# Column-layout pick masks in a two-layer graph kernel: row scans give only each row's reach, TensorE counts block 0

## The diff under test

- `in_adj_cols`, a copy of adj in another layout (columns on partitions), is a new input, and is loaded straight into `picked`; a row's picks are no longer turned by TensorE nor stored by ScalarE.
- Of the rows of blocks 1 to 7 VectorE still makes the two scans and the padding (`scan`); `sum_signs` on ScalarE takes the sum of the signs of the counts. TensorE spreads the result over all partitions (`turn_reach`), ScalarE turns it into a byte mask for each chunk of 512 columns (`near_rows`), and VectorE ands it onto the adjacency (`pick`). The padding is turned by TensorE (`turn_pads`) and put in by `pad_rows`.
- For block 0, TensorE counts along the columns with triangles of ones (`count_tile`), and ScalarE makes the masks from the counts (`near_first`).
- `sum_picks` takes 512 columns in one matmul instead of 256 (128 in block 0 and part of block 1), contiguous instead of every fourth byte.
- The remainders `h_lo` of the features are subtracted by GpSimd instead of VectorE.
- Rows are numbered (b e p) instead of (b p e); the dummy matmuls ahead of the first block are gone.

```diff
+            def sum_picks(b, c):           # PE
+                pe.wait_ge(picks_ready, NB * b + c + 1)
+                if c == 0:
+                    pe.wait_ge(padded, b + 1)
+                if first and b >= 1:
                     pe.wait_ge(hid_lo, b)
...
+                            nc.tensor.matmul(agg[:, d, :], half[:, c * E + e, d * P:(d + 1) * P],
+                                             picked8[:, b % 2, c * E + e, :],
...
+            def turn_reach(b):             # PE
+                pe.wait_ge(summed, E * b)
+                pe.wait_ge(padded, b + 1)
...
+            def near_rows(b, c):           # ACT
+                g = b * NB + c
+                act.wait_ge(reach_turned, b)
+                act.wait_ge(picks_ready, g - 1)
+                nc.scalar.activation(near[:, g % 2, 0:2, :], far, ACT.Relu, scale=-256.0 / (PICK * PICK_BYTE),
+                                     bias=reach[:, 2 * c:2 * c + 1])
+                nc.scalar.activation(near[:, g % 2, 2:4, :], far, ACT.Relu, ...).then_inc(near_ready, 1)
+            def sum_signs(k):              # ACT
+                    act.wait_ge(counted, k + 1)
+                        nc.scalar.activation(past[k % 2], past[k % 2], ACT.Sign,
+                                             accum_out=spread[:, k % E:k % E + 1]).then_inc(summed, 1)
+            def pick(b, c):                # DVE
+                dve.wait_ge(near_ready, g + 1)
+                tiles = picked32[:, b % 2, c * E:(c + 1) * E, :]
+                nc.vector.tensor_tensor(tiles, tiles, near32[:, g % 2], ALU.bitwise_and).then_inc(picks_ready, 1)
+            def pad_rows(b):               # DVE
+                dve.wait_ge(pads_turned, b)
...
             # PE, blocks 2 to 7
+                sum_picks(b, 0); sum_picks(b, 1)
                 up_all(b - 1)
+                sum_picks(b, 2); sum_picks(b, 3)
                 down(b - 1)
+                turn_pads(b + 1)
+                sum_picks(b, 4)
+                turn_reach(b + 1)
+                sum_picks(b, 5); sum_picks(b, 6)
                 turn_h2(b - 1)
+                sum_picks(b, 7)
                 add_self(b); project_q(b - 1); project_v(b - 1)
             # DVE, blocks 2 to 7
+                hid_low(b - 1); q_low(b - 2); v_low(b - 2)
+                pick(b, 4); scan_all(4 * b + 2); pick(b, 5); pick(b, 6)
+                scan_all(4 * b + 3); pick(b, 7); scan_all(4 * b + 4)
+                add_residual(b - 1); pad_rows(b + 1); scale_h(b - 1)
+                pick(b + 1, 0); pick(b + 1, 1); h_low(b - 1)
+                scan_all(4 * b + 5); pick(b + 1, 2); pick(b + 1, 3)
             # ACT, blocks 2 to 7
+                near_rows(b, 4); near_rows(b, 5); [relu(b - 1, c) for c in range(HC)]
+                sum_signs(4 * b + 2); near_rows(b, 6); near_rows(b, 7)
+                sum_signs(4 * b + 3); sum_signs(4 * b + 4)
                 std_h(b - 1); store_x1(b - 1); relu_h(b - 1)
+                near_rows(b + 1, 0); near_rows(b + 1, 1)
                 h_high(b - 1); load_xres(b)
+                near_rows(b + 1, 2); sum_signs(4 * b + 5)
                 hid_high(b); q_high(b - 1); v_high(b - 1)
+                near_rows(b + 1, 3)
                 store_q(b - 1)
```

More of the change, by code:

```diff
@@ L28 @@
 P = 128
-REGION = 145856
+REGION = 145824
 N = 4096
@@ L49 @@
 LN = 4
-ROWS = 5
-MOVES = 16
-TURNED_ON_PE = (0, 1, 2, 3)
+ROWS = 3
+FAR = 2.0 ** 13
 NMASK = 4
[L56 to L66, removed]
+FIRST = (1, 2, 3, 4, 5, 6, 7, 0)
 class Order:
@@ L110, in two_layers @@
         ident16 = sb("ident16", [P, P], F16)
+        step = sb("step", [P, 1], F16)
         ones = sb("ones", [P, P], F32)
@@ L167, in two_layers @@
         nbias = carve([LN + 1, E], F32, 4)
+        at_end = at[0]
+        at[0] = hid_at
+        upto = carve([P], F16, 2)
+        after = carve([P], F16, 2)
+        every = carve([P], F16, 2)
+        first_counts = carve([BLK], F32, 4)
+        first_pad = carve([BLK], U8, 1)
+        reach_i = carve([NB * 2 + 2], I32, 4)
+        at[0] = at_end
         x_in = [kT[c // LN][:].rearrange("p c n -> p (c n)").bitcast(F32).rearrange(
@@ L244, in _ @@
         def _(sp):
[L245 to L278, removed]
+            def load_rows(k):
+                if k >= ROWS:
+                    sp.wait_ge(counted, k - ROWS + 1)
+                sp.dma_start(rows[:, k % ROWS, :], adj_v[1 + k // E, :, k % E, :]).then_inc(rows_loaded[k % ROWS], 16)
@@ L284, in _ @@
             load_x(4)
             load_x(5)
-            load_rows(0, 2)
+            load_cols(0, 4)
+            load_rows(1)
+            load_cols(0, 5)
             load_x(6)
             load_x(7)
-            load_rows(0, 3)
-            load_rows(1, 0)
+            load_cols(0, 6)
+            load_cols(0, 7)
+            load_rows(2)
+            for c in range(NB):
+                load_cols(1, c)
             sp.dma_start(b1_col, b1.rearrange("(c p) -> p c", p=P),
@@ L294, in _ @@
             sp.dma_start(x1, x_v[0]).then_inc(xres_loaded, 16)
+            for k in range(3, 7):
+                load_rows(k)
             def load_q(i):
@@ L312, in store_out @@
                 sp.dma_start(out_v[i], out_sb).then_inc(out_stored, 16)
[L314 to L319, removed]
+            for b in range(1, NB):
+                if b < NB - 1:
+                    sp.wait_ge(agg_done, b)
+                    for c in range(NB):
+                        load_cols(b + 1, c)
+                for k in range(7 if b == 1 else 4 * b + 5, min(4 * b + 9, (NB - 1) * E)):
+                    load_rows(k)
+            sp.wait_ge(picks_ready, NB * NB)
             load_q(0)
@@ L359, in post @@
                                             ALU.subtract).then_inc(act_lo, 1)
+            for i in range(NB):
+                pool.wait_ge(h_hi_ready, i + 1)
+                c = FIRST[i]
+                nc.gpsimd.tensor_tensor(h_lo[:, c * E:(c + 1) * E, :], h_f[i % LN],
+                                        h_hi[:, c * E:(c + 1) * E, :], ALU.subtract).then_inc(h_ready, 1)
             pool.wait_ge(b_loaded, 32)
@@ L376, in _ @@
             nc.vector.memset(eps_col[:], EPS).then_inc(dve_consts, 1)
[L377 to L383, removed]
+            for c in count:
+                order.mark(nc.vector.memset(c[:, 1:2], -float(PICK)))
+            dve.wait_ge(place_ready, 3)
+            nc.vector.tensor_scalar(reach[:, 0:2 * NB + 1], reach_i[:, 0:2 * NB + 1], 256.0, 1.0, ALU.mult,
+                                    ALU.add).then_inc(reach_ready, 1)
@@ L384, in piece, with scan @@
+            order.mark(nc.vector.tensor_copy(reach[:, 2 * NB + 1:], reach_i[:, 2 * NB + 1:]))
+            def scan(k, n):
+                buf, before = past[k % 2], -float(PICK)
+                byte = rows[:, k % ROWS, :].rearrange("p (w t) -> p w t", t=2)
                 half = PAIRS // 2
                 if n == 0:
-                    dve.wait_ge(adj_loaded[m % ROWS], 16 * (m // ROWS + 1))
-                    if b > 0 or q > 0:
-                        dve.wait_ge(picks_ready, E * b + q)
@@ L401, in piece @@
                     order.wait()
[L402 to L420, removed]
@@ new lines, in scan_all @@
+            def scan_all(k):
+                if k < (NB - 1) * E:
+                    for n in range(3):
+                        scan(k, n)
+            def pick(b, c):
+                g = b * NB + c
+                dve.wait_ge(near_ready, g + 1)
+                dve.wait_ge(cols_loaded[b % 2][c], 16 * (b // 2 + 1))
+                if b == 0 and c == NB - 1:
+                    dve.wait_ge(total_ready, 1)
+                elif b == 0:
+                    dve.wait_ge(tile_counted, (c + 1) * E + 2)
+                tiles = picked32[:, b % 2, c * E:(c + 1) * E, :]
+                nc.vector.tensor_tensor(tiles, tiles, near32[:, g % 2], ALU.bitwise_and).then_inc(picks_ready, 1)
@@ L467, in ln0_b @@
                 scale(c % LN, 2).then_inc(ln0_scale, 1)
-            pieces(0, 2)
             ln0_a(0)
-            pieces(2, 4)
+            scan(0, 0)
             ln0_b(0)
+            pick(0, 0)
             ln0_a(2)
-            pieces(4, 5)
+            pick(0, 1)
+            scan(0, 1)
+            scan(0, 2)
             ln0_b(2)
-            pieces(5, 6)
-            split_h(0)
-            pieces(6, 8)
+            pick(0, 2)
             ln0_a(4)
-            pieces(8, 9)
+            scan_all(1)
+            pick(0, 3)
             ln0_b(4)
-            split_h(2)
+            pick(0, 4)
             ln0_a(6)
-            pieces(9, 10)
+            scan_all(2)
+            pick(0, 5)
             ln0_b(6)
-            pieces(10, 11)
-            split_h(4)
-            pieces(11, 14)
-            split_h(6)
-            pieces(14, 18)
+            pick(0, 6)
+            scan_all(3)
+            pick(0, 7)
+            pad_first()
+            pad_rows(1)
             def hid_low(b):
@@ L532, in w_low @@
```

(229 more changed lines are left out.)

221 lines of the change are left out of this document (104 added, 117 removed).

## What the kernel has to compute

```python
h = max(layernorm(x), 0)                       # x: 4096 x 256
# layer 0: each row takes the 16 first picks of its row of adj (top_k of a 0/1 row:
# its first 16 ones; where a row has fewer, its lowest columns that hold 0 fill up)
_, idx = top_k(adj.astype(f32), 16)
hidden = h + sum(h[idx], axis=1) / 16
x = x + relu(hidden @ W1 + b1) @ W2 + b2
# layer 1: attention masked by adj.T
h = max(layernorm(x), 0)
q, k, v = h @ Wq.T, h @ Wk.T, h @ Wv.T
scores = where(adj.T, q @ k.T, -1e30)
out = x + where(adj.T, softmax(scores, axis=1), 0) @ v
```

## The kernel as it stood

| what | value |
|---|---|
| time, median of 3 runs | 1172.7 us (1169.93 to 1177.51) |
| the profiled execution: its time, its span | 1172.59 us, 1170.8 us |
| PE / PEld busy | 1108.1 us (95%) / 804.5 us (69%) |
| DVE / ACT / POOL busy | 931.4 (80%) / 560.2 (48%) / 355.8 (30%) us |
| mean granted clock of TensorE | 0.98 |
| HBM read / written | 52.30 / 12.58 MB |

### Its profile

The page is one execution under the profiler, slowest core; times in us unless marked ns, Lnnn a source line. Parts: engine busy times, 40 slices in busy tenths (PEclk is TensorE's granted clock), DMA queues, the critical chain, the costliest instruction groups (busy, mean ns, idle before and its releaser), DMA issues.

```text
span 1170.8 us, 22388 instructions
## 1 busy us (share of the span) xinstructions
PE 1108.1 (95%) x8412; PEld 804.5 (69%) x8412; DVE 931.4 (80%) x1012; ACT 560.2 (48%) x586; POOL 355.8 (30%) x179
## 2 busy tenths in 40 slices
PE   4687899999999998989999999999999999999988
PEld 4585778878788784536666666666666666666677
DVE  6979596978869723799889889889879889889880
ACT  4723243443434324436554655655554555555474
POOL 0003020120201202005433443533443444444465
PEclk8798999999999999999999999999999999999999
DMA  9111212212222102221001201102102002001010
GB/s 334 40 55 36 71 57 90 73 61 77 80 74 90 38 23 69 72 65 33 20 27 37 68 22 47 61 18 65 43 27 72 27 27 72 27 27 63 0 37 18
DMA packets 48802, 65.61 MB, mean 56 GB/s; under 512 B 3056, under 2 KB 37232, under 8 KB 48752
## 3 DMA queue, kind: packets, MB, share of 16 engines
q1 hardware_dynamic: 10032, 34.22, 8.7%
q10 hardware_dynamic: 38720, 30.68, 8.2%
HBM read 52.30 MB, written 12.58 MB: 55 GB/s over the span
## 4 chain that ended last, share of the span: by engine, by line
issue 67%; POOL 21%; PE 5%; DVE 4%; ACT 1%; POOLq 1%; DMA 0%; ACTq 0%; DVEq 0%
POOL region L370 17%; POOL region L358 3%; POOL region L355 2%; PE ps L954 2%; PE ps L1147 1%; PE ps L1149 1%; PE ps L1148 1%; DVE region L430 1%; DVE region L437 1%; DVE region L393 1%; DVE region L389 1%; ACT v_lo L707 0%; ACT region L719 0%; DMA region<-in_adj 0%; ACTq L804 0%
## 5 line engine op out<-in xcount | busy, mean ns | idle before, releaser
L370 POOL TENSOR_TENSOR region<-region 128x1024 f16<-128x1024 f32 x128 | 291.9, 2281 | 403.9 <-ACT region L891 403.8
L1147 PE MATMUL ps<-v_hi,region 128*128 (+1 forms) x1024 | 279.7, 273 | 4.2 <-ACT region L903 4.2
L1149 PE MATMUL ps<-v_hi,region 128*128 (+1 forms) x1024 | 279.4, 273 | 0.0
L1148 PE MATMUL ps<-v_lo,region 128*128 (+1 forms) x1024 | 278.7, 272 | 0.0
L1132 PE MATMUL ps<-region,kT_hi 128*128 (+1 forms) x1024 | 265.2, 380 | 9.5 <-DVE region L579 5.1
L890 ACT ACTIVATE region<-region 128x1024 f16 (+1 forms) x128 | 135.2, 1056 | 290.2 <-DVE region L615 282.6
L954 PE MATMUL ps<-region 128*128 128x256 fp8e4 (+1 forms) x2336 | 241.4, 263 | 27.5 <-DVE region L430 24.0
L954 PEld LDWEIGHTS ps<-region 128*128 128x128 f16 x2336 | 208.3, 99 | 56.4 <-DVE region L430 25.5
L579 DVE SCALAR_TENSOR_TENSOR region<-region,ps 128x512 f32 (+2 forms) x256 | 168.2, 680 | 50.5 <-PE ps L1132 47.1
L593 DVE TENSOR_TENSOR region<-region 128x1024 f32<-128x1024 f32 x112 | 187.3, 1672 | 19.7 <-DVE region L579 15.1
L1132 PEld LDWEIGHTS ps<-region,kT_hi 128*128 (+1 forms) x1024 | 100.0, 98 | 113.6 <-issue 13.2
(11 more groups left out here) (91 smaller groups left out, 925.5 us busy)
## 6 DMA issues: line engine op xcount, KB each, us to landing
region<-in_adj SPq DMA_DIRECT2D x32, 512.0 KB, 3.9
region<-in_adj ACTq DMA_DIRECT2D x64, 256.0 KB, 3.1
x_scratch<-region ACTq DMA_DIRECT2D x8, 512.0 KB, 2.9
q_scratch<-region ACTq DMA_DIRECT2D x8, 512.0 KB, 2.7
region<-q_scratch SPq DMA_DIRECT2D x8, 512.0 KB, 4.6
region<-x_scratch SPq DMA_DIRECT2D x8, 512.0 KB, 4.3
out<-region SPq DMA_DIRECT2D x8, 512.0 KB, 2.6
region<-in_x ACTq DMA_DIRECT2D x7, 512.0 KB, 3.4
```

What stands on the lines that cost most here:

```text
L370: nc.gpsimd.tensor_tensor(p_lo[:, slot], p_f[:, slot % 2], p_hi[:, slot], ALU.subtract).then_inc(p_ready, 1)
L1147: nc.tensor.matmul(acc[:, e, 0:D + 1], hi, v_hi[:, tile, 0:D + 1], start=first, stop=False)
L1148: nc.tensor.matmul(acc[:, e, 0:D], hi, v_lo[:, tile, :], start=False, stop=False)
L1149: last = nc.tensor.matmul(acc[:, e, 0:D + 1], lo, v_hi[:, tile, 0:D + 1], start=False, stop=final)
```

## Forecast, written ahead of the run

TensorE bounds the first stage, but the list order puts the other engines on its path: 48 + 4 - 3 + 13 + 5 - 20 = +47 us, predicting 1220 us, range 1180 to 1258.

## Measured

The kernel now needs 7.2% more time.

The changed kernel takes 1258.24 us (median of 4 runs, 1253.86 to 1259.24) against 1172.4 us: 1.0719 times as long, 95% interval 1.0675 to 1.0763. The profiled execution's span is 1256.2 us, 85.4 us more than before (1170.8 us).

A forecast was written before the change was run, and what follows sets the result against it.

The forecast's parts named there:

- two holes of about 7 us in TensorE: First stage, each steady block: TensorE idles some 7 us before `turn_reach` and about 7 us before the next block's sums.
- TensorE's own work: First stage: four turns of 0.9 us gone, about 0.9 us of small turns added; about 3 us a block less.
- Sums of 512 contiguous columns: TensorE's sums: 128 of 512 columns at 0.22 us cost about the same as 256 of 256 columns, 28 us a block.
- The start: Before the first block's sums are read out: without four tiles of scans and turns it gains about 20 us.
- The lower clock: TensorE in the first stage: the lower clock that broken work shows (0.84) may cost 5 us more.
- Blocks 2 to 5: Steady blocks of the first stage: each loses 12 us to TensorE's waits, 48 us in the sum.
- The mask passes: Masks for a block's rows: two 1024-element passes take 2.05 us, estimated from the 1.02 us copy.
- Block 1: First stage, block 1: loses about 13 us.
- block 6: First stage, block 6: loses some 4 us.
- block 7: First stage, block 7: gains 3 us.
- the attention: The stage after the last block's sums: stays as it is.
- The strongest way to a faster kernel: Shorter waits, TensorE full, 3 us a block and 20 us of start remain: about 1133 us; faster by over 1% 0.12.

## Looking back

### Why the direction was right and the size too small

The forecast was 1220 us, 1180 to 1258; the 1258.2 us measured stand at its upper end.

**The main cause of the 86 us: the order in which VectorE and ScalarE work off their lists makes TensorE wait, twice in a block.** The prediction followed one block through the three lists and found two holes of about 7 us in TensorE, one where the sums' result is read out only behind a scan, a sum of signs and a mask of the next block, one where the padding stands behind a scan, the residual and the norm; the trace shows 8.5 and 4.6 us. Of the 8.5 us, 1.9 are a term that the forecast did not have: half of the scan in that hole took 4.26 us instead of 2.35, because GpSimd's addition for the residual was running when it started. A block takes 64.0 us (61 forecast, 49.3 before). This is shown and not only argued: with nothing but the order of the two lists changed from block 2 on, all work and TensorE's list the same, the kernel took 1191.9 us instead of 1258.2, a block 48.7 us. Undoing the two holes one at a time gave 1222.7 us (the read-out moved ahead) and 1240.4 us (the padding moved ahead); that is 36 and 18 us less.

**TensorE's own work: right.** The prediction took 3 us a block off. With the holes closed a block is 48.7 us, of which about 2 us are small waits of TensorE, against 49.3 us before, when TensorE was busy all the time; so its own work is 2 to 3 us less. Sums of 512 contiguous columns go at the same pace per column as sums of 256 columns taken at every fourth byte: 7.07 us for 32, or 0.22 us each, against 14.27 us for 128, or 0.11.

**The start: the step that failed.** The prediction had the start 20 us shorter, because four tiles' scans, subtractions and turns fall away; what replaces them, the count of block 0 on TensorE and its masks on ScalarE, it put at nothing, without a reason. The start was 17 us longer: the first read-out of the sums begins at 101.4 us instead of 84.4. The count goes tile by tile between TensorE and ScalarE: 93 matmuls of 512 columns, and 32 mask passes that take 21.1 us, beside 16.4 us in which ScalarE waits for the next count (7.9 of them while TensorE makes sums that stand ahead of it). TensorE in turn waits 26.8 us for masks, 24.7 of them in four places where ScalarE first normalizes features. The lower clock is in it too: six counts and 16 sums took 6.8, 6.4 and 6.6 us behind three of these waits (granted clock 0.68 to 0.73), and 4.8 us where no such wait stood ahead of them (1.00). Five more us of the 17 are order again: the sums of block 0 end at about 94.9 us, but ScalarE makes a mask of block 1 ahead of reading them, and VectorE waits for a second mask and ands both; with the read-out put ahead of these masks it began 1.2 us after the sums' end instead of 6.5.

That this chain sets the start is shown in part. Doubling ScalarE's passes moved the read-out by 10.2 us, while 7 us of the 18 added went into its waits for TensorE: the chain runs through both engines. GpSimd's remainders are not in it: with them back on VectorE the kernel took 1258.9 us and the read-out stayed at 101.2. What the norm's place in ScalarE's list and the dummy matmuls that the change took out are worth was not tried.

The term of the sum that was mis-sized is this one: -20 forecast, +17 measured, 37 of the 38 us by which the forecast fell short. The errors of the other terms nearly cancel, which is luck. The prediction had priced the start by what falls away and did not follow ScalarE's list there, as it had for the steady block.

**The other terms.** Blocks 2 to 5 were to lose 12 us each and lost 14 to 15. The lower clock was to cost 5 us in all beside that; it is within the 14 to 15, and cost more: behind the two holes of a block, 32 sums took 7.9 to 9.7 us instead of 7.07, which makes 2.5, 4.1, 3.7 and 2.7 us in the four blocks, 13 together. The mask passes were priced by a copy of 1.02 us and take 1.10 to 1.17. The Trainium skill, "ScalarE: Activation LUTs", section "What ACT_TABLE_LOAD costs", gives an activation whose bias is a pointer per partition 280 ns and 0.833 ns for each element, which makes 1.13 us for 1024 as an estimate from that page; the trace agrees with 1.10 to 1.17. Block 1 was to lose 13 us and lost 5 (why was not looked for), block 6 lost 5 (4 forecast), block 7 gained 2 (3 forecast), and the attention took 2.1 us more.

**The strongest way to a faster kernel, named as TensorE staying full, did not come.** Closing the holes by order alone, in the first two blocks as well, gives 1180.2 us, still 1.0055 times the kernel before (1.0035 to 1.0074). What is left over it is mostly the start: the first read-out at 96.5 us against 84.4; from there to the last read-out the kernel is 7 us faster than before. Whether block 0's count can be cheaper than its scans was not tried.

### What to carry to other kernels

When work moves from a full engine to ones with room, walk through one steady round of each engine's list, item by item with durations from the rows, and ask of whatever the full engine waits for what stands ahead of it that it does not need. Spare busy time says nothing about that: VectorE and ScalarE were busy for about half of a window in the changed kernel, and TensorE waited for them. Read-outs of accumulators and whatever frees a buffer belong ahead of the next round's preparation. Do the same for the start, and price what comes in as well as what falls away: here a count handed from one engine to the other tile by tile brought 16.4 us of waiting on ScalarE beside 21.1 us of mask passes.

### What the runs showed of the hardware

GpSimd and VectorE held one another up whole instructions at a time. In the changed kernel's timeline, VectorE's sum of 128x8 elements, which takes 0.17 us at 11.34 us, with GpSimd idle, lasts exactly as long as GpSimd's subtraction that started with it, and a scan of 2.35 us takes 4.21 when it starts in the next one:

```profile
19.04 2.13 POOL L378 TENSOR_TENSOR region<-v_lo,region 128x1024 f16<-128x1024 f32 x1 [15.68 <-ACT region L774]
19.05 2.14 DVE L476 TENSOR_TENSOR region<-region 128x8 f32<-128x8 f32 x1
...
22.09 2.29 POOL L378 TENSOR_TENSOR region<-v_lo,region 128x1024 f16<-128x1024 f32 x1 [0.92 <-ACT region L774]
22.31 4.21 DVE L417 TENSOR_TENSOR_SCAN region<-region 128x1024 bf16<-128x1024 uint8 x1
...
36.09 2.29 DVE L413 TENSOR_TENSOR_SCAN region<-region 128x1024 bf16<-128x1024 uint8 x1
36.51 3.78 POOL L378 TENSOR_TENSOR region<-v_lo,region 128x1024 f16<-128x1024 f32 x1 [0.94 <-ACT region L774]
```

The last two lines show the other direction: GpSimd's subtraction began 0.4 us into a scan and took 3.78 us instead of 2.13. The Trainium skill, "SBUF — State Buffer", section "Who interferes with whom", says that a VectorE instruction with two inputs in SBUF contends with a GpSimd instruction that reads SBUF. It calls the shared ports an exclusive lock and says that the order of issue decides who blocks. The trace agrees: 2.14 us against 2.13, 4.21 is about the 2.07 us that GpSimd still had to run and the scan's own 2.35, and 3.78 is about the 1.87 us that the scan still had to run and the subtraction's own 2.13.

TensorE's granted clock fell to 0.87 in a stretch in which TensorE was busy 36.7 of 50 us, and was 1.00 in the same stretch with the lists reordered, where it was busy 47.0 us. 1.00 is the upper of its two levels, 2.4 GHz. Behind a hole it ran at the lower one, 1.2 GHz, for a while: in the start, after 6.95 idle us, the granted clock was 0.50 from 22.65 to 25.19 us and the products of 512 columns began 0.40 to 0.43 us apart (22.65, 23.05, 23.48 us), where from 29.48 us on it was 1.00 and they began 0.22 us apart.
